# Moving SBUF buffers by 32 and by 864 bytes in a transformer block on one core

## The chip, the cores and the metric

The kernel runs on 1 core of one Trainium2 chip. The metric is the device time in microseconds of one execution; less is better. Before the change the median of 3 runs is 1734.61 us (1730.53 to 1741.16).

## What is computed

One transformer block with conditioning, on x of 32 sequences x 128 tokens x 576 features, all in float32:

```python
mod = silu(c) @ ada_w.T + ada_b
shift_msa, scale_msa, gate_msa, shift_mlp, scale_mlp, gate_mlp = split(mod, 6)   # both gates through tanh
h = modulate(rmsnorm(x, g1, D), scale_msa, shift_msa)
qkv = h @ qkv_w.T + qkv_b                      # 16 heads of 36
q, k = rmsnorm(q, qg, 36) * 36 ** -0.5, rmsnorm(k, kg, 36)
o = softmax(q @ k.T) @ v
x = x + gate_msa * (o @ proj_w.T + proj_b)
h2 = modulate(rmsnorm(x, g2, D), scale_mlp, shift_mlp)
m = gelu(h2 @ fc1_w.T + fc1_b) @ fc2_w.T + fc2_b    # hidden size 2304
x = x + gate_mlp * m
```

## The kernel before

The float32 products are made from split operands: each operand is a part "hi" in the type float32r and a rest "lo", and a product is the sum hi x hi, hi x lo, lo x hi, three matmuls accumulating in PSUM. A contraction over 576 features takes 4 blocks of 128 and a last one that holds the remaining 64 twice, so one output tile takes 14 matmuls.

Attention (`attention_stage`) runs over 32 sequences, and in each over 4 groups g of 4 heads. Per group the QKV product (L661, function `qkv`) streams 432 columns of the weights wq_hi, wq_lo, wq_x, wq_y, with blocks of h_hi and h_lo as the weights in the array (the stationary operand); then come transposes of stack (L673), scores (L681), transposes of the probabilities (L691), and products with v (L697, L699). Per sequence the output projection (L722) streams wp beside ot_hi and ot_lo. The sequences are pipelined; the order of each engine is written out by hand.

The MLP (`mlp_stage`) has two parts. The first product (L1567, `fc1_tile`) runs over 9 blocks of sequences (2, 2, then 4 each), and in each over 9 steps n and 2 halves t: 14 matmuls, each streaming 256 columns (blocks 0 and 1) or 512 (blocks 2 to 8) of the normed input, with a 128 x 128 block of the weights w1 as the stationary operand. Block 0 reads h2_hi and h2_lo, the later ones hb_hi and hb_lo, two buffers in turn. GELU (L1589, ACT) and sums (L1599 to L1602, DVE) follow, and the results g go to DRAM. The second product (L1780, and L1739 for the last steps) runs over 16 pairs of sequences by a scheme with 7 products for a 2 x 2 block product: in each pair 9 steps k, and in each step 7 x 3 = 21 matmuls that stream 288 columns of w2_hi or w2_lo, beside blocks of a_hi (three buffers, k modulo 3) and a_lo (six slots, in turn). Its a operands come from DRAM by DMA (SP's queue), are completed by DVE (L1910) and split by ACT (L1832) and DVE (L1916).

For each matmul TensorE runs a weight load of its stationary operand (PEld) and the matmul itself (PE). The load for the next matmul lies beside the running one.

SBUF addresses come from two places. Attention's tiles are allocated one behind the other by `sb(name, shape, dt)`, each rounded up to a multiple of 32 bytes. The MLP's tiles lie at computed addresses, over attention's memory, by the class `Places`: w1, then the first two w2 buffers, g, x, tail_hi, small vectors (`small`, L133), then `w2_back` (L135) for a third w2 buffer, and behind it `h(1)` and `h(0)` (L138), each 20480 bytes. In `mlp_stage` the list `h_at` takes these; hb_hi and hb_lo lie there, and once the first product is done the fourth w2 buffer, a_hi_1, a_hi_2, a_lo_4, a_lo_5, c, p1, u2, u3 and u4.

Of the kernel before, what the change touches and what calls it, by code (L numbers as in the profile page):

```python
# [24 lines left out]
F32 = mybir.dt.float32  # L25
# [7 lines left out]
P = 128  # L33
# [28 lines left out]
def build(nc, x, cond_t, g1, g2, qkv_wt, qkv_b, qg, kg, proj_wt, proj_b,  # L62
# [10 lines left out]
    with ExitStack() as whole:  # L73
        def keep_sb(name, shape, dt):
            return whole.enter_context(nc.sbuf_tensor(name, shape, dt))

        def next_at():
            return (nc.sbuf_base + 31) // 32 * 32


        coef = keep_sb("coef", [P, 4, KT, B], F32)
        ident = keep_sb("ident", [P, P], F32)
        minus_half = keep_sb("minus_half", [P, 2 * HG], F32)

        h2_at = [next_at()]
        h2_hi = keep_sb("h2_hi", [P, KT, 2, T], F32R)
        h2_at.append(next_at())
        h2_lo = keep_sb("h2_lo", [P, KT, 2, T], F32R)
        early_at = next_at()
        early_pairs = [w1_pair(nc, keep_sb, n) for n in range(EARLY)]  # L90
        places = Places(next_at(), early_at, h2_at)

        def mlp(done, x_rows, x_normed, x_scratch):
            return mlp_stage(nc, whole, fc1_w, fc1_tail, fc1_bt, fc2_w, gate2_d, gb2_d, x1_d, x1g_d, g_d, out, coef,
                             ident, minus_half, h2_hi, h2_lo, early_pairs, places, done, x_rows, x_normed, x_scratch)

        attention_stage(nc, x, cond_t, g1, g2, qkv_wt, qkv_b, qg, kg, proj_wt, proj_b, fc2_b, ada_wt, ada_b,
                        fc1_w, fc1_tail, gate1_d, gate2_d, gb2_d, x1_d, coef, ident, minus_half,
                        h2_hi, h2_lo, early_pairs, places, mlp)
# [3 lines left out]
class Places:  # L103
# [29 lines left out]
        return self.tail() + self.C  # L133

    def w2_back(self):  # L135
        return self.small() + 160

    def h(self, i):  # L138
        return self.w2_back() + self.W2 + (1 - i) * self.H
# [96 lines left out]
def attention_stage(nc, x, cond_t, g1, g2, qkv_wt, qkv_b, qg, kg, proj_wt, proj_b, fc2_b, ada_wt, ada_b,  # L236
# [3 lines left out]
    with ExitStack() as ctx, ExitStack() as memory:  # L240
        def sb(name, shape, dt):
            return memory.enter_context(nc.sbuf_tensor(name, shape, dt))
# [31 lines left out]
        xss = sb("xss", [P, 1], F32)  # L274
        xr = sb("xr", [P, 2], F32)
        xn = sb("xn", [P, DX], F32)
        h = sb("h", [P, DX], F32)
        h_hi = sb("h_hi", [P, 2, DX], F32R)
        h_lo = sb("h_lo", [P, DX], F32R)
# [1794 lines left out]
```

## Time and profile before

| | |
|---|---|
| median of 3 runs | 1734.61 us |
| profiled execution | 1734.3 us, span on the core 1732.5 us |
| mean granted TensorE clock | 0.994 |
| PE busy | 1697.6 us, 98% |
| PEld (weight loads) busy | 1540.6 us, 89% |
| DVE / ACT / POOL busy | 1139.4 / 957.7 / 504.8 us |
| moved by DMA | 244.04 MB |

The span is what lies between the first and the last instruction on the core. PE is TensorE's matmuls, DVE is VectorE, ACT ScalarE, POOL GpSimd. A matmul's busy time reaches into that of the next, since they are pipelined, so the spacing of matmuls is read from their starts. Attention runs to about 810 us, the first MLP product to about 1318 us, the second to the end.

### The profile page before, as it was taken

The numbers are of one execution on the slowest core, as the hardware profiler recorded it, in microseconds if no ns is written. First come the engines' busy times: TensorE is split into PE (matmuls) and PEld (weight loads), VectorE is DVE, ScalarE is ACT, GpSimd is POOL, SyncE is SP. The second block draws the span as 40 slices with busy tenths as digits, with TensorE's granted clock in tenths as the row PEclk, the third lists the DMA queues.
The fourth block names the chain that finished last, engine by engine and source line by source line (L and its number), as shares of the span: only waits on it lengthen the run. The fifth ranks groups of instructions, "written<-read, shape, count | busy, mean of one in ns | idle before, by whom it ended". The sixth has DMA issues, their size and how long they took to land.

```text
span 1732.5 us, 35575 instructions
## 1 busy us (share of the span) xinstructions
PE 1697.6 (98%) x11672; PEld 1540.6 (89%) x11672; DVE 1139.4 (66%) x2724; ACT 957.7 (55%) x2165; POOL 504.8 (29%) x740
## 2 busy tenths in 40 slices
PE   6999999999999999999999999999999999999998
PEld 3799999999999999998998888888888999999998
DVE  4788888888888888887633433432336666766676
ACT  4777777777777777776754434443434333333332
POOL 1355555565555555554011111111000000000000
PEclk8999999999999999999999999999999999999999
DMA  9501111111011111023546676666356676666665
GB/s 257 159 29 55 37 45 54 54 54 54 33 49 54 54 54 48 34 70 110 183 167 225 219 241 229 231 224 230 132 186 205 206 221 202 208 218 205 200 217 178
DMA packets 111443, 244.04 MB, mean 141 GB/s; under 512 B 12160, under 2 KB 27276, under 8 KB 111376
## 3 DMA queue, kind: packets, MB, share of 16 engines
q1 hardware_dynamic: 111376, 243.17, 43.7%
q8 instruction: 39, 0.64, 0.1%
q14 instruction: 28, 0.23, 0.0%
HBM read 157.97 MB, written 85.16 MB: 140 GB/s over the span
## 4 chain that ended last, share of the span: by engine, by line
PE 94%; DVE 2%; DMA 1%; ACT 1%; SPq 1%; issue 1%; DVEq 0%; ACTq 0%
PE acc L1567 27%; PE acc L1780 22%; PE q_ps L661 20%; PE y_ps L722 7%; PE pt_ps L691 3%; PE ts_ps L681 3%; PE ts_ps L673 2%; PE tk_ps L673 2%; PE o_ps L697 1%; PE y_ps L599 1%; PE y_ps L641 1%; PE y_ps L709 1%; PE acc L1718 1%; PE o_ps L699 1%; DMA ada<-ada_b_dram 1%
## 5 line engine op out<-in xcount | busy, mean ns | idle before, releaser
L1303 POOL TENSOR_TENSOR rpow<-ssg,minus_half 128x8 f32<-128x8 f32 x128 | 221.9, 1734 | 320.6 <-DVE ssg L1200 320.6
L1780 PE MATMUL acc<-w_hi,a_hi 128*128 128x288 f32 x987 | 292.9, 297 | 4.0 <-DVE a_lo L1916 3.8
L1780 PE MATMUL acc<-w_hi,a_lo 128*128 128x288 f32 x987 | 291.4, 295 | 0.0
L1780 PE MATMUL acc<-w_lo,a_hi 128*128 128x288 f32 x987 | 291.1, 295 | 0.0
L1832 ACT ACTIVATE a_hi<-a_lo_raw 128x896 fp32r<-128x896 f32 x144 | 137.0, 952 | 218.1 <-PE acc L1780 217.3
L1589 ACT ACTIVATE g<-acc,fc_b 128x512 f32<-128x512 f32 (+1 forms) x162 | 101.9, 639 | 247.4 <-PE acc L1567 241.6
L897 ACT ACTIVATE pr<-ts_ps,neg_max 128x128 f32<-128x128 f32 x512 | 145.5, 367 | 97.5 <-DVE neg_max L1151 97.4
L1780 PEld LDWEIGHTS acc<-w_hi,a_hi 128*128 128x128 f32 x987 | 185.9, 188 | 7.6 <-issue 4.4
L1599 DVE TENSOR_TENSOR g<-g 128x256 f32<-128x256 f32 (+1 forms) x81 | 31.9, 394 | 237.9 <-ACT g L1589 237.9
L1780 PEld LDWEIGHTS acc<-w_lo,a_hi 128*128 128x128 f32 x987 | 185.7, 188 | 0.0
L1780 PEld LDWEIGHTS acc<-w_hi,a_lo 128*128 128x128 f32 x987 | 185.7, 188 | 0.0
L1916 DVE TENSOR_TENSOR a_lo<-a_lo_raw,a_hi 128x896 fp32r<-128x896 f32 x144 | 156.5, 1087 | 16.8 <-ACT a_hi L1832 15.9
L1567 PE MATMUL acc<-hb_hi,w_hi 128*128 128x512 f32 (+1 forms) x576 | 152.0, 386 | 0.3 <-DVE hb_lo L1890 0.3
L1567 PE MATMUL acc<-hb_hi,w_lo 128*128 128x512 f32 (+1 forms) x576 | 150.0, 382 | 0.0
L1567 PE MATMUL acc<-hb_lo,w_hi 128*128 128x512 f32 (+1 forms) x576 | 149.8, 382 | 0.0
L661 PE MATMUL q_ps<-wq_lo,h_hi 128*128 128x432 f32 x512 | 149.5, 374 | 0.0
L1140 DVE SCALAR_TENSOR_TENSOR pt_lo<-pt_ps,pt_hi 128x512 f16<-128x512 f32 x128 | 87.6, 684 | 81.5 <-ACT pt_hi L905 81.5
L661 PE MATMUL q_ps<-wq_hi,h_hi 128*128 128x432 f32 x512 | 132.3, 380 | 7.5 <-DVE wq_x L1028 6.6
L1567 PEld LDWEIGHTS acc<-hb_lo,w_hi 128*128 128x128 f32 x576 | 104.9, 189 | 22.8
L1567 PEld LDWEIGHTS acc<-hb_hi,w_lo 128*128 128x128 f32 x576 | 104.8, 188 | 22.8
L947 ACT ACTIVATE qs<-ts_ps 108x512 fp32r<-108x512 f32 x128 | 76.6, 598 | 84.3 <-PE ts_ps L673 84.3
L1567 PEld LDWEIGHTS acc<-hb_hi,w_hi 128*128 128x128 f32 x576 | 102.6, 188 | 21.7 <-DVE hb_lo L1890 0.5
(202 smaller groups left out, 3868.7 us busy)
## 6 DMA issues: line engine op xcount, KB each, us to landing
a_lo_raw<-gelu_sums SPq DMA_DIRECT2D x144, 384.0 KB, 3.3
gelu_sums<-g SPq DMA_DIRECT2D x63, 768.0 KB, 4.0
xin<-x_dram SPq DMA_DIRECT2D x32, 288.0 KB, 2.9
xres<-x_dram SPq DMA_DIRECT2D x32, 288.0 KB, 3.2
gate<-gate_msa_rows SPq DMA_DIRECT2D x32, 288.0 KB, 4.0
x_after_attention<-x SPq DMA_DIRECT2D x32, 288.0 KB, 2.1
row<-x_after_attention SPq DMA_DIRECT2D x32, 288.0 KB, 4.4
bias<-gated_fc_bias_rows SPq DMA_DIRECT2D x32, 288.0 KB, 4.7
```

Of the source, the lines that this page charges most:

```text
L661: ins = nc.tensor.matmul(q_ps[:, g % 2, 0:GC], a[:, k * P:(k + 1) * P], mov, start=(n == 0), stop=(n == 13))
L673: ins = nc.tensor.transpose(dst[0:ST, i * T:(i + 1) * T].bitcast(F32R), stack[:, c:c + ST], ident_r[:, :])
L722: ins = nc.tensor.matmul(y_ps[:, c, 0:NH], a[:, k * P:(k + 1) * P], mov, start=(n == 0), stop=(n == 13))
L897: nc.scalar.activation(pr[:, i * T:(i + 1) * T], ts_ps[:, i * T:(i + 1) * T], ACT.Exp, bias=neg_max[:, i:i + 1]).then_inc(exp_done, 1)
L947: nc.scalar.activation(qs[0:ST, :], ts_ps[0:ST, :], ACT.Copy).then_inc(stack_read, 1)
L1140: nc.vector.scalar_tensor_tensor(out=pt_lo[:, :], in0=pt_ps[:, :], scalar=P_SCALE, in1=pt_hi[:, :], op0=ALU.mult, op1=ALU.subtract).then_i ...
L1303: nc.gpsimd.tensor_tensor(rpow[:, :], ssg[:, :], minus_half[:, :], ALU.pow).then_inc(qk_pow, 1)
L1567: ins = nc.tensor.matmul(dst, w, a, start=(i == 0), stop=(i == len(passes) - 1))
L1589: nc.scalar.activation(g[q % 2][:, 0:pairs, 2 * t:2 * t + 2, :].rearrange("p a s t -> p a (s t)"), banks_of(blk, n)[t].rearrange("p (a s) ...
L1780: ins = nc.tensor.matmul(acc[:, bank, 0:NH], a[:, s, :], w[:, s, :], start=(k == 0 and j == 0), stop=(k == MP - 1 and j == 2))
L1832: nc.scalar.activation(a_hi[k % 3][:, :, :], a_f[s][:, :, :], ACT.Copy).then_inc(a_hi_made, 1)
L1916: nc.vector.tensor_tensor(a_lo[s][:, :, :], a_f[s][:, :, :], a_hi[k % 3][:, :, :].bitcast(F32), ALU.subtract).then_inc(a_split, 1)
```

## The change

Two constants of the layout change; the added tile `spacer` is read and written by nothing.

```diff
     def w2_back(self):
-        return self.small() + 160
+        return self.small() + 1024
@@
         xn = sb("xn", [P, DX], F32)
+        spacer = sb("spacer", [P, 8], F32)
         h = sb("h", [P, DX], F32)
```

All attention tiles from h on (h, h_hi, h_lo, o, ot_hi, ot_lo, xres, gate1, gated, x1, gb2_stage, sq, ss, ssg, rpow, rqk, qk, stack, v, v_rest, qs, ks, neg_max, pr, pt_hi, pt_lo, rden, o_sum, zero) lie 32 bytes higher; all MLP tiles from w2_back on lie 864 bytes higher. No other tile moves. The instructions, their operands' shapes, their waits and their order are the same on every engine. Byte addresses within a partition of the matmuls' operands in the built program (in brackets: modulo 256):

| tile | before | after |
|---|---|---|
| wq_hi, wq_lo, wp_hi, wp_lo | 48288, 75936, 117408, 126624 (160 each) | the same |
| h_hi, h_lo | 180416, 185536 (192) | 180448, 185568 (224) |
| ot_hi, ot_lo | 190656, 193216 (192) | 190688, 193248 (224) |
| stack | 209728 (64) | 209760 (96) |
| ident_r | 172416 (128) | the same |
| qs, ks | 217280, 219328 (192) | 217312, 219360 (224) |
| h2_hi, h2_lo | 19616, 24736 (160) | the same |
| w1_hi_2, and all other w1 tiles | 48288 (160 each) | the same |
| hb_hi_0, hb_lo_0, hb_hi_1, hb_lo_1 | 207424, 217664, 186944, 197184 (64) | 208288, 218528, 187808, 198048 (160) |
| w2_lo_2, w2_lo_3 | 170816, 186944 (64) | 171680, 187808 (160) |
| w2_hi_2, w2_hi_3 | 178880, 195008 (192) | 179744, 195872 (32) |
| the other w2_lo; w2_hi | (160); (32) | the same |
| a_hi_0; a_hi_1, a_hi_2 | 19616 (160); 203072, 211008 (64) | 19616 (160); 203936, 211872 (160) |
| a_lo_0 to a_lo_3; a_lo_4, a_lo_5 | (160); 207424, 214592 (64) | (160); 208288, 215456 (160) |

Within these tiles a contraction block of 128 columns is 512 bytes, one product's slice of w2 1152 bytes, a group's columns of wq 1728 bytes.

## Rows read from the trace of the kernel before

**Rows 1.** The page: span and instructions; busy time of PE and PEld.
```profile
span 1732.5 us, 35575 instructions
PE 1697.6 (98%) x11672; PEld 1540.6 (89%) x11672; DVE 1139.4 (66%) x2724; ACT 957.7 (55%) x2165; POOL 504.8 (29%) x740
```

**Rows 2.** The page: the chain that ended last, share of the span by engine.
```profile
PE 94%; DVE 2%; DMA 1%; ACT 1%; SPq 1%; issue 1%; DVEq 0%; ACTq 0%
```

**Rows 3.** Busy time by stretch (us): attention, first MLP product, second.
```profile
core 0: us, PE busy (x) PEld busy (x) DVE busy (x) ACT busy (x) POOL busy (x), PEclk, DMA share, GB/s
400.00:600.00 200.00, 199.68 (x1600) 186.72 (x1599) 167.79 (x464) 145.46 (x396) 117.06 (x179) 1.00 0.16 53
1000.00:1240.00 240.00, 240.00 (x1069) 193.98 (x1068) 79.06 (x177) 99.69 (x195) 40.00 (x37) 1.00 0.65 220
1500.00:1700.00 200.00, 199.98 (x1495) 198.41 (x1495) 135.41 (x229) 69.78 (x78) 0.00 (x0) 1.00 0.68 209
```

**Rows 4.** Groups by line and form on PE; columns as in the first row.
```profile
line engine op names shapes xcount | busy us, mean ns | idle before us <-releasers
L1780 PE MATMUL acc<-w_hi,a_hi 128*128 128x288 f32 x987 | 292.9, 297 | 4.0 <-DVE a_lo L1916 3.8
...
L1567 PE MATMUL acc<-hb_hi,w_hi 128*128 128x512 f32 x504 | 140.3, 400 | 0.3 <-DVE hb_lo L1890 0.3
...
L661 PE MATMUL q_ps<-wq_hi,h_hi 128*128 128x432 f32 x512 | 132.3, 380 | 7.5 <-DVE wq_x L1028 6.6
...
L1567 PE MATMUL acc<-hb_hi,w_hi 128*128 128x256 f32 x72 | 11.7, 284 | 0.0
```

**Rows 5.** Timeline, PE: tiles of 256 columns, end of block 0, start of block 1.
```profile
start us, us, engine line op out<-in xcount [idle before <-releaser]
856.42 0.64 PE L1567 MATMUL acc<-h_hi,w_hi 128*128 128x256 f32 x4
...
859.78 0.63 PE L1567 MATMUL acc<-hb_hi,w_hi 128*128 128x256 f32 x4
...
863.07 0.40 PE L1567 MATMUL acc<-hb_hi,w_hi 128*128 128x256 f32 x2
```

**Rows 6.** Timeline, PE: starts of two successive tiles of 512 columns.
```profile
1000.85 0.40 PE L1567 MATMUL acc<-hb_hi,w_hi 128*128 128x512 f32 x1
...
1004.13 1.10 PE L1567 MATMUL acc<-hb_hi,w_hi 128*128 128x512 f32 x4
```

**Rows 7.** Timeline, PE: QKV of one sequence, groups 0 to 3, passes with h_lo.
```profile
401.44 0.95 PE L661 MATMUL q_ps<-wq_hi,h_lo 128*128 128x432 f32 x4
402.23 0.36 PE L661 MATMUL q_ps<-wq_y,h_lo 128*128 128x432 f32 x1
...
408.03 0.94 PE L661 MATMUL q_ps<-wq_hi,h_lo 128*128 128x432 f32 x4
408.80 0.35 PE L661 MATMUL q_ps<-wq_y,h_lo 128*128 128x432 f32 x1
...
414.54 0.96 PE L661 MATMUL q_ps<-wq_hi,h_lo 128*128 128x432 f32 x4
415.33 0.36 PE L661 MATMUL q_ps<-wq_y,h_lo 128*128 128x432 f32 x1
...
419.74 0.95 PE L661 MATMUL q_ps<-wq_hi,h_lo 128*128 128x432 f32 x4
420.52 0.36 PE L661 MATMUL q_ps<-wq_y,h_lo 128*128 128x432 f32 x1
```

**Rows 8.** Timeline, PE: starts of steps of the second MLP product.
```profile
1491.63 0.29 PE L1780 MATMUL acc<-w_hi,a_hi 128*128 128x288 f32 x1
...
1494.39 0.29 PE L1780 MATMUL acc<-w_hi,a_hi 128*128 128x288 f32 x1
...
1503.00 0.30 PE L1780 MATMUL acc<-w_hi,a_hi 128*128 128x288 f32 x1
...
1516.94 0.29 PE L1780 MATMUL acc<-w_hi,a_hi 128*128 128x288 f32 x1
...
1519.74 0.30 PE L1780 MATMUL acc<-w_hi,a_hi 128*128 128x288 f32 x1
```

**Rows 9.** By tile a_hi: duration ns min/median/max, first and last start us, forms.
```profile
L1832 ACT ACTIVATE a_hi<-a_lo_raw x144: 931/953/957, 1312.6 to 1719.7; 128x896 fp32r<-128x896 f32 x144
L1916 DVE TENSOR_TENSOR a_lo<-a_lo_raw,a_hi x144: 1079/1085/1094, 1316.2 to 1720.7; 128x896 fp32r<-128x896 f32 x144
```

## Prediction

> **What bounds the kernel now.** I read the page first. TensorE (PE) is busy for 1697.6 of 1732.5 us and its weight loads (PEld) for 1540.6 [rows 1], and the chain that ended last is PE for 94% of the span [rows 2]. The view by stretches says the same of each stage: in attention 199.68 of 200 us are PE's, in the first MLP product 240.00 of 240, in the second 199.98 of 200, at a granted clock of 1.00, the higher of its two levels, 2.4 GHz [rows 3]. VectorE (DVE), ScalarE (ACT) and the DMA engines have slack in all three. So what the change can do, it does through the spacing of matmuls, and the durations in the grouped view are no spacing: a matmul of 288 columns lasts 297 ns there [rows 4], while the timeline starts one every 0.13 us [rows 8]. I take every price from starts in the timeline.
>
> Four kinds of matmul fill most of the span. Counted from the loops: L1567 with 512 columns, 7 blocks x 9 steps x 2 x 14 = 1764; L1567 with 256 columns from hb (block 1), 9 x 2 x 14 = 252; L1780 and L1739, 16 pairs x 9 x 21 = 3024; L661, 32 x 4 x 14 = 1792. Block 1's first products, 72 of the 252, and the 987 and 512 in the groups agree [rows 4].
>
> **What the change does, part by part.** No instruction comes, goes or moves: each engine has the same instructions with the same waits in the same order. Only addresses change. The moved operands of the split products (h, ot, stack, hb, some of w2 and a) start at multiples of 64 bytes; both shifts, 32 and 864 = 13 x 64 + 32, put them 32 past one. wq, wp, w1 and the other w2 and a tiles lie there already. So the point is the distance between what a matmul streams and the weights that are loaded beside it, those of the next matmul. I call "distance" the streamed operand's address minus the loaded operand's, modulo 256.
>
> *First MLP product, L1567.* From block 1 on it streams hb (before: 64 modulo 256) beside weights w1 (160): distance 160. After: 0. Block 0 has distance 0 already (h2 and w1 both at 160), and it stands right beside block 1, with the same 256 columns, the same loop, no wait between them. Its last two tiles of 14 matmuls start at 856.42 and end at 859.78: 3.36 / 28 = 120.0 ns each; the next two, of block 1, end at 863.07: 3.29 / 28 = 117.5 ns [rows 5]. So distance 0 costs 2.5 ns a matmul there, or 2.1%. With 512 columns and distance 160 a tile takes 1004.13 - 1000.85 = 3.28 us, 234.3 ns each [rows 6]; no row has 512 columns at distance 0. Each matmul has one weight load of 128 columns whatever it streams, so I take the 2.5 ns per matmul: (1764 + 252) x 2.5 = +5.0 us. Upper end, 2.1% of the time: 1764 x 0.2343 + 252 x 0.1175 = 443 us, +9.3 us. Lower end from the best spacing per streamed column that any row shows, 192.5 ns for 432 columns [rows 7], 0.446 ns against 234.3 / 512 = 0.458: 2.6% of 443 us, -11.5 us.
>
> The Trainium skill says on its page "TensorE: Matmul & The Clock Gate", section "Step-by-step: what each phase is for", that TensorE reads streamed operand and weights through two independent ports, so that loading the next weights takes nothing from the running matmul. By that rule distances are indifferent and this term is 0 us. The trace speaks against it in a small way: 120.0 and 117.5 ns side by side.
>
> *Second MLP product, L1780.* Today its tiles are mixed: of w2 and a, those in the moved region (w2_2, w2_3, a_hi_1, a_hi_2, a_lo_4, a_lo_5) at multiples of 64, the others not. After, every operand is at 32 past a multiple of 64 and all distances are 0 or 128. Two kinds of step have that already, those of w2_6 with a_hi_0 and a_lo_0, or with a_hi_0 and a_lo_3: 21 matmuls in 1494.39 - 1491.63 = 2.76 us (131.4 ns) and in 1519.74 - 1516.94 = 2.80 us (133.3 ns). The five steps before the second, k = 1 to 5, take 1516.94 - 1503.00 = 13.94 us for 105 matmuls, 132.8 ns [rows 8]; one of them, w2_2 with a_hi_2 and a_lo_5, has distances 0 and 128 too, the others are mixed. (The steps of w2_0 hold a wait for PSUM and are left out.) Mean of the two unmixed ones 132.4: -0.4 x 3024 = -1.2 us. Ends: all at 131.4, -4.2 us; all at 133.3, +1.5 us.
>
> *QKV product, L661.* It streams wq beside h_hi and h_lo. wq does not move; h_hi and h_lo (192 modulo 256) go to 224. The group's column offset of 1728 bytes makes the distance differ by group: 224, 160, 96 and 32 for g = 0 to 3, after the change 192, 128, 64 and 0 (a contraction block further is 27 x 256 bytes in wq and 512 in h, so it changes nothing). Four matmuls from h_lo take 0.79, 0.77, 0.79 and 0.78 us, that is 197.5, 192.5, 197.5 and 195 ns [rows 7]. The new distances lie between the old ones; halfway values are 195, 195, 196.25 and 196.25, mean 195.6, and the mean now is 195.6. So 0. Ends: every group at 192.5, -3.1 x 1792 = -5.6 us, or at 197.5, +1.9 x 1792 = +3.4 us.
>
> *Output projection (896 matmuls) and the transposes of stack (1024).* Distances shift by 32 too; nothing tells which way. I take 0 and, as ends, the 2.5 ns of L1567 either way: 2.2 us and 2.6 us. Scores (L681) and probability products (L697, L699) have both operands moved by 32, so their distance stays: 0. The fp32 transposes against ident get 0 as well, inside that end.
>
> *The other engines.* Six slots of a_lo are read in turn by L1916, two of them at multiples of 64 and four not, and its 144 instructions all lie between 1079 and 1094 ns; ACT's L1832 writes three a_hi buffers, one at 32 past a multiple of 64 and two at one, in 931 to 957 ns, median 953 [rows 9]. So a start at 0 or 32 modulo 64 is worth nothing measurable there, 0 us, and these engines hide under PE anyway. If that cover went, 1% of L1832 would be 1.4 us.
>
> Sum: +5.0 - 1.2 = +3.8 us on the profiled execution's own 1734.3 us (span 1732.5 and 1.8 around it), 1738 us. That execution lies 0.3 us below the median of the three timed ones, 1734.61, which themselves spread from 1730.53 to 1741.16. All ends together: -11.5 - 4.2 - 5.6 - 2.2 - 2.6 = -26 us, and +9.3 + 1.5 + 3.4 + 2.2 + 2.6 = +19 us. About 1% (17 us) is what a measurement of this kernel can tell from no change.
>
> **The rivals.** *No effect.* The spacing depends on something else that differs between block 0 and block 1, such as how the starts fall against some regular event, and distance is indifferent. For it: distances 224 and 96 give the same 197.5 ns. Against it: four groups of the same loop differ by up to 5 ns though they run alike. Time 1734 us. The two-port rule of the Trainium skill's TensorE page leads to the same time; rows 5 speak against it.
>
> *Slower.* Distance 0 is a state in which stream and load meet at every step, and its cost grows with the columns streamed. Place: L1567 from block 1 on; it decides if a tile of 14 with 512 columns takes 3.35 us in place of 3.28. Price: +9.3 us there, and if attention's new distances, multiples of 64, do the same, 2.1% of 1792 x 0.1956 = 351 us, +7.4 us, with +1.5 in L1780: 1734.3 + 18.2 = 1752.5 us. For it: the 120.0 ns of block 0 repeats tile after tile. Against: L1780 at distances 0 and 128 is not slow.
>
> *Faster.* With long streams distance 0 turns out the cheap state, as the quicker of the two unmixed steps (131.4 ns) hints: L1567 at 0.446 ns a column, -11.5, and L1780 at 131.4, -4.2: 1718.6 us. Against it: block 0.
>
> *Another engine becomes the bound,* because its moved operands get slower. Rows 9 speak against it, and PE waited for nothing in the three stretches. I price it at up to +5 us: 1739 us.
>
> **How the numbers follow.** Chances: my forecast (up by some 0 to 8 us) 0.50; no effect 0.22; slower 0.15; faster 0.11; another engine 0.02. The likeliest case gives 1738 us. Range 1727 to 1748: it takes the forecast and no effect whole with the spread of the timed runs (about 5 us either way), and about half of either outer case. More than 1% slower (above 1752) is half of the slower rival, 0.08; more than 1% faster (below 1717) somewhat under half of the faster one, 0.05; the rest, 0.87, is within 1%.
>
> **What would show it.** Right: block 1's tiles of 256 columns go from 117.5 to 120.0 ns a matmul; those of 512 columns from 3.28 to about 3.31 us; L1780's steps lie between 2.76 and 2.80 us; L661's four groups change places but keep their mean; block 0, L681 and the other engines' durations stay. Wrong: a 512-column tile under 3.25 or over 3.35 us, L661's mean off by over 2 ns, or waits of PE in the middle of a stage.

## The result and the profile after

| | before | after |
|---|---|---|
| median | 1734.66 us (1730.53 to 1741.16, 6 runs) | 1721.04 us (1719.16 to 1724.2, 6 runs) |
| profiled execution: time, span | 1734.3, 1732.5 us | 1719.16, 1717.4 us |
| PE busy / PEld busy | 1697.6 / 1540.6 us | 1684.5 / 1537.9 us |

The ratio is 0.9919 with an interval of 0.9898 to 0.9941: the changed kernel is 0.8% faster, and its time lies 6 us below the range of the prediction (1727 to 1748). The page answers to [rows 1] and [rows 2]: the same instructions, PE as the bound as before, and 13.1 us less of PE's busy time.

```profile
span 1717.4 us, 35575 instructions
...
PE 1684.5 (98%) x11672; PEld 1537.9 (90%) x11672; DVE 1140.1 (66%) x2724; ACT 958.0 (56%) x2165; POOL 505.1 (29%) x740
...
PE 94%; DVE 2%; ACT 1%; DMA 1%; issue 1%; SPq 1%; DVEq 0%; ACTq 0%
```

All lines of the changed kernel behind the spacer stand one lower: L1567 is L1568 now, L1780 is L1781, L661 is L662. The busy time by stretch, with the columns of [rows 3]:

```profile
400.00:600.00 200.00, 199.79 (x1608) 187.05 (x1607) 168.55 (x466) 145.15 (x395) 116.37 (x180) 1.00 0.16 53
1000.00:1240.00 240.00, 240.00 (x1099) 198.88 (x1098) 82.50 (x182) 102.69 (x203) 39.29 (x38) 1.00 0.65 222
1500.00:1700.00 200.00, 199.99 (x1502) 198.48 (x1501) 135.78 (x232) 71.08 (x80) 0.00 (x0) 1.00 0.69 212
```

PE is busy nearly all the time in both kernels, at the same granted clock of 1.00, so the busy share tells nothing; the count does. In 240 us of the first MLP product PE runs 1099 matmuls where it ran 1069 [rows 3], 2.8% more. In attention it is 1608 for 1600, in the second product 1502 for 1495; attention's window holds matmuls of many lengths, and its count is a coarse measure.

The timeline of PE after the change has the prices: QKV, the last tile of block 0 but one, tiles of block 1, two tiles of 512 columns, the first matmul of the second product, and marks 21 matmuls apart in it.

```profile
400.25 0.94 PE L662 MATMUL q_ps<-wq_hi,h_lo 128*128 128x432 f32 x4
401.03 0.35 PE L662 MATMUL q_ps<-wq_y,h_lo 128*128 128x432 f32 x1
...
854.04 0.64 PE L1568 MATMUL acc<-h_hi,w_hi 128*128 128x256 f32 x4
...
855.72 0.64 PE L1568 MATMUL acc<-h_hi,w_hi 128*128 128x256 f32 x4
...
857.56 0.71 PE L1568 MATMUL acc<-hb_hi,w_hi 128*128 128x256 f32 x4
...
859.31 0.64 PE L1568 MATMUL acc<-hb_hi,w_hi 128*128 128x256 f32 x4
...
860.99 0.64 PE L1568 MATMUL acc<-hb_hi,w_hi 128*128 128x256 f32 x4
...
993.10 1.07 PE L1568 MATMUL acc<-hb_hi,w_hi 128*128 128x512 f32 x4
...
996.27 1.07 PE L1568 MATMUL acc<-hb_hi,w_hi 128*128 128x512 f32 x4
...
1304.72 0.29 PE L1781 MATMUL acc<-w_hi,a_hi 128*128 128x288 f32 x1
...
1487.65 0.29 PE L1781 MATMUL acc<-w_hi,a_hi 128*128 128x288 f32 x1
...
1490.39 0.29 PE L1781 MATMUL acc<-w_hi,a_hi 128*128 128x288 f32 x1
...
1493.17 0.29 PE L1781 MATMUL acc<-w_hi,a_hi 128*128 128x288 f32 x1
```

The same first matmul of the second product in the kernel before:

```profile
1318.35 0.29 PE L1780 MATMUL acc<-w_hi,a_hi 128*128 128x288 f32 x1
```

Three stages follow from these starts. Block 1 begins at 857.56 instead of 859.78 us [rows 5]: 2.2 us less in attention and block 0, of which the experiments below bear out about 1.4. From there to the second product it takes 1304.72 - 857.56 = 447.16 us instead of 1318.35 - 859.78 = 458.57: **11.4 us gained in the first MLP product.** From there to the end of the span it is 412.68 instead of 414.15 us, 1.5 gained. Together 15.1 us, the whole difference of the spans. The medians lie 13.6 us apart; the execution profiled after the change is the quickest of its six.

In the first product a tile of 14 matmuls with 512 columns takes 996.27 - 993.10 = 3.17 us, 226.7 ns each (also the mean over the trace, without the tiles beside transposes), against 3.28 us and 234.3 ns [rows 6]. Tiles of 256 columns take 1.68 us, 120.0 ns each, in block 0 and now in block 1 too, where they took 117.5 [rows 5].

### The profile page after: what moved, and what is told of

It reads as the page before. It is cut to its first block, busy times and chain, and to the rows that moved or that the text cites. A ratio compares the mean times of both kernels' runs of the same rounds, so it can differ in the third digit from the quotient of the medians.

```text
span 1717.4 us, 35575 instructions
## 1 busy us (share of the span) xinstructions
PE 1684.5 (98%) x11672; PEld 1537.9 (90%) x11672; DVE 1140.1 (66%) x2724; ACT 958.0 (56%) x2165; POOL 505.1 (29%) x740
## 4 chain that ended last, share of the span: by engine, by line
PE 94%; DVE 2%; ACT 1%; DMA 1%; issue 1%; SPq 1%; DVEq 0%; ACTq 0%
PE acc L1568 27%; PE acc L1781 22%; PE q_ps L662 20%; PE y_ps L723 7%; PE pt_ps L692 3%; PE ts_ps L682 3%; PE ts_ps L674 2%; PE tk_ps L674 2%; PE o_ps L698 2%; PE y_ps L600 1%; PE y_ps L642 1%; PE y_ps L710 1%; PE o_ps L700 1%; PE acc L1719 1%; DMA ada<-ada_b_dram 1%
## 5 line engine op out<-in xcount | busy, mean ns | idle before, releaser
L1781 PE MATMUL acc<-w_hi,a_hi 128*128 128x288 f32 x987 | 293.5, 297 | 4.0 <-DVE a_lo L1917 3.8
L1781 PE MATMUL acc<-w_lo,a_hi 128*128 128x288 f32 x987 | 290.4, 294 | 0.0
L1781 PE MATMUL acc<-w_hi,a_lo 128*128 128x288 f32 x987 | 290.1, 294 | 0.0
L1781 PEld LDWEIGHTS acc<-w_hi,a_hi 128*128 128x128 f32 x987 | 185.5, 188 | 7.7 <-issue 4.4
L1781 PEld LDWEIGHTS acc<-w_lo,a_hi 128*128 128x128 f32 x987 | 185.8, 188 | 0.0
L1781 PEld LDWEIGHTS acc<-w_hi,a_lo 128*128 128x128 f32 x987 | 185.8, 188 | 0.0
L1568 PE MATMUL acc<-hb_hi,w_hi 128*128 128x512 f32 (+1 forms) x576 | 149.4, 381 | 0.2 <-DVE hb_lo L1891 0.2
L662 PE MATMUL q_ps<-wq_lo,h_hi 128*128 128x432 f32 x512 | 149.5, 374 | 0.0
L1568 PE MATMUL acc<-hb_hi,w_lo 128*128 128x512 f32 (+1 forms) x576 | 146.6, 376 | 0.0
L1568 PE MATMUL acc<-hb_lo,w_hi 128*128 128x512 f32 (+1 forms) x576 | 146.3, 376 | 0.0
L662 PE MATMUL q_ps<-wq_hi,h_hi 128*128 128x432 f32 x512 | 132.4, 380 | 6.5 <-DVE wq_x L1029 5.8
L1568 PEld LDWEIGHTS acc<-hb_hi,w_lo 128*128 128x128 f32 x576 | 104.5, 188 | 20.1
L1568 PEld LDWEIGHTS acc<-hb_lo,w_hi 128*128 128x128 f32 x576 | 104.5, 188 | 19.8
L662 PE MATMUL q_ps<-wq_hi,h_lo 128*128 128x432 f32 x512 | 121.6, 359 | 0.0
```

What stands on the lines that cost most here:

```text
L662: ins = nc.tensor.matmul(q_ps[:, g % 2, 0:GC], a[:, k * P:(k + 1) * P], mov, start=(n == 0), stop=(n == 13))
L1568: ins = nc.tensor.matmul(dst, w, a, start=(i == 0), stop=(i == len(passes) - 1))
L1781: ins = nc.tensor.matmul(acc[:, bank, 0:NH], a[:, s, :], w[:, s, :], start=(k == 0 and j == 0), stop=(k == MP - 1 and j == 2))
```

## The experiments

"Distance" is used as in the prediction. All edits are made on the kernel before unless said otherwise. A time without a range is that of one execution; the kernel before, measured beside these runs, took 1735.29 to 1737.73 us (medians, or one execution). Spacings are worked out from starts of tiles in each kernel's own timeline, and mean those of the settled tiles, away from the transposes.

**Which part.** The first two runs make one shift each: the MLP's buffers alone (`e1_mlp_only`) and attention's alone (`e2_attention_only`).

```diff
-        return self.small() + 160
+        return self.small() + 1024
```

> The 864 bytes alone: MLP tiles from w2_back on at their new addresses, attention as before. Theory A (the distance between streamed operand and loaded weights, modulo 256, sets the spacing): 512-column tiles of the first MLP product take 3.17 us as in the changed kernel, in place of 3.28, and nearly the whole gain is here: 1734.7 - 13 = about 1722 us. Theory B (the attention shift matters, for instance through what it does to the timing of all that follows): under half of the gain, 1728 us or more.

```diff
+        spacer = sb("spacer", [P, 8], F32)
         h = sb("h", [P, DX], F32)
```

> The 32 bytes alone: attention's tiles from h on at their new addresses, the MLP as before. Theory A: first-product tiles stay at 3.28 us; attention gains 1 to 2 us, so 1733 us, not to be told from before. Theory B: over half of the gain, under 1728 us.

The MLP's shift alone gives 1720.9 us (1716.24 to 1722.64, 4 runs), ratio 0.9916 (0.989 to 0.9943), with 226.7 and 120.0 ns in the first product. Two of its tiles of 512 columns take 3.17 us each:

```profile
993.37 1.07 PE L1567 MATMUL acc<-hb_hi,w_hi 128*128 128x512 f32 x4
...
996.54 1.07 PE L1567 MATMUL acc<-hb_hi,w_hi 128*128 128x512 f32 x4
```

Attention's shift alone gives 1734.23 us (1731.33 to 1737.28, 10 runs), ratio 0.9988 (0.9975 to 1.0001), with tiles of 512 columns at 3.28 us as before:

```profile
997.08 1.09 PE L1568 MATMUL acc<-hb_hi,w_hi 128*128 128x512 f32 x4
...
1000.36 1.09 PE L1568 MATMUL acc<-hb_hi,w_hi 128*128 128x512 f32 x4
```

So nearly the whole gain is the MLP's. What attention's shift gives, about 1 us by the medians, lies inside the interval, but the traces tell it. From the first QKV matmul of the third sequence to that of the thirty-first, all at a granted clock of 1.00, it takes 665.3 us in `e2_attention_only` and 665.5 in the changed kernel. It takes 667.0 in the kernel before and 666.3 to 667.1 in the seven other runs whose attention tiles lie as before: about 1.4 us gained. QKV's mean spacing goes from 196.6 to 196.1 ns there and the output projection's from 133.3 to 132.1. The start of block 1 alone would not show this. It comes at 854.74 us in `e1_mlp_only`, 5 us earlier than before with the same attention, in part because the third sequence begins anywhere from 87.7 to 93.7 us; the granted clock up to there is between 0.93 and 0.96.

The stretch from block 1 to the second product does not vary like that. It takes 458.6 us in `e2_attention_only` and 447.1 in `e1_mlp_only`, as before and after the change.

**Is it the distance, or the start itself?** `e3_mlp_256` moves the MLP's buffers by 96 bytes instead of 864, which gives the same remainder modulo 256. `e4_all_up_96` moves every tile of attention and MLP behind h2 by 96 bytes, weights included, so that hb starts where it does after the change (160) but the distance stays 160. `e5_both_at_64` leaves hb at 64, where it was, and puts the weights at 64 too: distance 0.

```diff
-        return self.small() + 160
+        return self.small() + 256
```

> MLP tiles up by 96 bytes in place of 864 (w2_back at small + 256): the same distance 0 modulo 256, other address bits above. Theory A: 512-column tiles of the first product take 3.17 us and 256-column matmuls 120.0 ns, as with 864. Rival (864 matters in itself, by address bits above 256, or by which end of SBUF the tiles reach): another spacing, 3.28 us if the gain was due to the higher bits.

```diff
+        spacer = keep_sb("spacer", [P, 24], F32)
```

> 96 bytes of space ahead of the first w1 tiles, no other edit: w1 goes from 160 to 0 modulo 256 and hb from 64 to 160, where the changed kernel has it. The distance stays 160 for blocks 1 to 8; for block 0, whose h2 does not move, it goes from 0 to 160. Theory A: 512-column tiles stay at 3.28 us, and block 0's tiles of 256 columns fall from 120.0 to about 117.5 ns a matmul. Rival (hb's own start, 32 past a multiple of 64 or 160 modulo 256, is what pays): 3.17 us.

```diff
+        spacer = keep_sb("spacer", [P, 40], F32)
...
-        return self.small() + 160
+        return self.small() + 256
```

> 160 bytes of space ahead of the first w1 tiles, and w2_back at small + 256: w1 lies at 64 modulo 256 and hb at 64, where hb was before the change; no large operand of the first product from block 1 on is at 160. Distance 0 for blocks 1 to 8, 96 for block 0. Theory A (distance alone): 512-column tiles take 3.17 us as in the changed kernel, block 1 locks at 120.0 ns. Rival (hb's start at 160, or all operands at 32 past a multiple of 64, is what pays): 3.28 us.

The times are 1719.11, 1736.24 and 1722.43 us: both kernels with distance 0 have the gain, the one with distance 160 has not. From block 1 to the second product they take 447.1, 458.6 and 447.2 us. The timeline of the kernel with everything 96 bytes up shows both sides, two tiles of block 0 and then two of 512 columns:

```profile
846.88 0.63 PE L1568 MATMUL acc<-h_hi,w_hi 128*128 128x256 f32 x4
...
848.52 0.63 PE L1568 MATMUL acc<-h_hi,w_hi 128*128 128x256 f32 x4
...
998.70 1.09 PE L1568 MATMUL acc<-hb_hi,w_hi 128*128 128x512 f32 x4
...
1001.98 1.09 PE L1568 MATMUL acc<-hb_hi,w_hi 128*128 128x512 f32 x4
```

The tile of 512 columns stays at 3.28 us although hb starts at the changed kernel's remainder. Block 0, whose weights moved away from h2, falls from 120.0 ns to 1.64 / 14 = 117.1 here (117 to 119 over its settled tiles). With both operands at 64 two tiles take 3.17 us each:

```profile
998.54 1.07 PE L1568 MATMUL acc<-hb_hi,w_hi 128*128 128x512 f32 x4
...
1001.71 1.07 PE L1568 MATMUL acc<-hb_hi,w_hi 128*128 128x512 f32 x4
```

So in the first product it is the distance, modulo 256; neither operand's own start does it, and the higher bits of the 864 bytes are indifferent.

**Which distances?** `e6_dist_64`, `e7_dist_128` and, after them, `e12_dist_32` put hb at other remainders, by small() + 320, + 384 and + 288 in the same line.

> Before, with w2_back at small + 320: distance 64 in the first product, hb at 224 modulo 256. If equal position modulo 64 is enough, 512-column tiles take 3.17 us and 256-column matmuls settle at 120.0 ns; if the distance modulo 256 counts, another spacing, by the QKV rows of the changed kernel (197 ns at distance 64 against 195.8 at 0) between 3.18 and 3.28 us.

> Before, with w2_back at small + 384: distance 128 in the first product, hb at 32 modulo 256. If the distance matters modulo 128 only, 3.17 us for a 512-column tile, as at 0; if modulo 256, another spacing: the 288-column rows give 133.1 ns at 128 against 131.1 at 0, so 3.20 to 3.28 us.

> Before, with w2_back at small + 288: distance 32 in the first product, hb at 192 modulo 256. From the runs so far (512 columns: 226.7 ns at 0, 229 at 64, 233 at 128, 234.3 at 160) a smooth dependence gives 227 to 229 ns and a tile of 3.18 to 3.21 us; if only multiples of 64 are good, 233 ns or more and 3.27 us.

| distance | time, us | block 1 to second product, us | 512 columns, ns a matmul | 256 columns (block 1), ns |
|---|---|---|---|---|
| 0 (after) | 1721.04 (median) | 447.2 | 226.7 | 120.0 |
| 32 | 1732.41 | 457.0 | 233.3 | 116.7 |
| 64 | 1722.5 | 449.8 | 228.9 | 117.8 |
| 128 | 1729.81 | 456.4 | 232.7 | 119.3 |
| 160 (before) | 1734.66 (median) | 458.6 | 234.3 | 117.5 |

So neither the remainder modulo 64 nor that modulo 128 decides: distances 64 and 128 both miss the 226.7 ns of distance 0.

Two starts each from the kernel at distance 64 (3.20 us a tile) and at distance 128 (3.27):

```profile
995.81 1.08 PE L1567 MATMUL acc<-hb_hi,w_hi 128*128 128x512 f32 x4
...
999.01 1.08 PE L1567 MATMUL acc<-hb_hi,w_hi 128*128 128x512 f32 x4
```

```profile
996.93 1.10 PE L1567 MATMUL acc<-hb_hi,w_hi 128*128 128x512 f32 x4
...
1000.20 1.10 PE L1567 MATMUL acc<-hb_hi,w_hi 128*128 128x512 f32 x4
```

And at distance 32, with 256 columns and with 512:

```profile
861.01 0.63 PE L1567 MATMUL acc<-hb_hi,w_hi 128*128 128x256 f32 x4
...
862.64 0.63 PE L1567 MATMUL acc<-hb_hi,w_hi 128*128 128x256 f32 x4
...
996.66 1.09 PE L1567 MATMUL acc<-hb_hi,w_hi 128*128 128x512 f32 x4
...
999.92 1.10 PE L1567 MATMUL acc<-hb_hi,w_hi 128*128 128x512 f32 x4
```

Distance 32 was meant to ask if the cost grows smoothly from 0 to 64, which wanted 227 to 229 ns at 512 columns. It is 233.3: the dependence is not smooth. It is also not one order for all widths. Distance 32 is the quickest of the five with 256 columns (1.63 / 14 = 116.4 in these rows) and costs about as much as 128 with 512.

**Does the width decide which is better?** `e9_cols384_0` (on the changed kernel) and `e10_cols384_160` (on the kernel before) let the 12 middle matmuls of each tile in blocks 2 to 8 stream 384 of their 512 columns, so nearly a quarter of those blocks' sums is left out.

```diff
-            ins = nc.tensor.matmul(dst, w, a, start=(i == 0), stop=(i == len(passes) - 1))
+            part = blk >= 2 and 0 < i < len(passes) - 1
+            ins = nc.tensor.matmul(dst[:, 0:384] if part else dst, w, a[:, 0:3, :] if part else a,
+                                   start=(i == 0), stop=(i == len(passes) - 1))
```

> The changed kernel (distance 0) with, in blocks 2 to 8 of the first product, the 12 middle matmuls of each 14 streaming 384 columns in place of 512; the last quarter of these sums is left out. Theory E (at distance 0 a matmul takes its columns at 2.4 GHz plus a fixed 13.3 ns, as 120.0 = 106.7 + 13.3 and 226.7 = 213.3 + 13.3): 160.0 + 13.3 = 173.3 ns a matmul, settled. Rival F (the excess grows with the columns everywhere, and 226.7 was a lucky end of its swing): about 160 x 1.098 = 175.7 ns, with a swing.

> The kernel before (distance 160) with the same 384 columns, the last quarter of the sums left out. Theory E: at distance 160 the excess grows with the columns (10.8 ns at 256, 21 ns at 512), so about 160.0 + 15.8 = 175.8 ns a matmul, with a swing from one to the next. Rival (distance 0 is just better for long streams): over 178 ns.

At distance 0, then at distance 160, four matmuls of 384 columns and the one after them:

```profile
1001.30 0.85 PE L1569 MATMUL acc<-hb_lo,w_hi 128*128 128x384 f32 x4
1001.99 0.39 PE L1569 MATMUL acc<-hb_lo,w_x 128*128 128x512 f32 x1
```

```profile
1001.07 0.86 PE L1568 MATMUL acc<-hb_lo,w_hi 128*128 128x384 f32 x4
1001.76 0.39 PE L1568 MATMUL acc<-hb_lo,w_x 128*128 128x512 f32 x1
```

Both take 0.69 us, and by the end of a tile single starts settle at 173.3 ns in both. After the matmul of 512 columns that opens each tile, the first three of 384 take 176 to 182 ns at distance 0 and 175 to 176 at distance 160, so over all of them distance 160 is the quicker: 173.9 ns against 174.6. The times, 1653.4 and 1655.55 us, are no closer comparison, since PE waits for other engines at times in these two. At distance 0 the settled value is what a fixed addition gives. At distance 160 an addition in proportion to the columns wanted 175.8 ns, which did not come: there the addition does not grow evenly with the width.

**Is it the weight load?** `e8_half_load_0` (on the changed kernel) and `e11_half_load_160` (on the kernel before) let the same 12 matmuls load 64 of their 128 weight columns and write 64 of 128 rows, so nearly half of those blocks' sums is left out.

```diff
-            ins = nc.tensor.matmul(dst, w, a, start=(i == 0), stop=(i == len(passes) - 1))
+            half = blk >= 2 and 0 < i < len(passes) - 1
+            ins = nc.tensor.matmul(dst[0:64] if half else dst, w[:, 0:64] if half else w, a,
+                                   start=(i == 0), stop=(i == len(passes) - 1))
```

> The changed kernel (distance 0) with, in blocks 2 to 8 of the first product, the 12 middle matmuls of each 14 loading only 64 of the 128 weight columns and writing 64 of 128 output rows; half of these sums is left out. The streamed columns stay 512. Theory C (the 13.3 ns above 512 cycles at 2.4 GHz belong to the weight load beside the stream): half the load, half the excess, 213.3 + 6.7 = 220.0 ns a matmul. Rival (the excess belongs to the matmul or its stream): 226.7 ns as before.

> The kernel before (distance 160) with half the weight columns in the 12 middle matmuls, as was done at distance 0, where it raised the spacing from 226.7 to 230 ns; half of these sums is left out. If the load beside the stream sets the excess at distance 160, the spacing falls from 234.3 to about 224 ns; if the two only fall into step or not, it comes out near the 230 ns of distance 0 with half loads.

Two tiles at distance 0 with half loads:

```profile
993.22 1.07 PE L1569 MATMUL acc<-hb_hi,w_hi 128*128 128x512 f32 x4
...
999.66 1.07 PE L1569 MATMUL acc<-hb_hi,w_hi 128*128 128x512 f32 x4
```

At distance 0 they take 6.44 / 28 = 230.0 ns a matmul, slower than with full loads, against expectations of 220.0 and 226.7; at distance 160 some 229, against 224 if the load set the cost and 230 if the two only fall into step or not. The times are 1723.33 and 1724.26 us. With half the load the two distances nearly agree, and single starts swing, between 224 and 236 ns at distance 0 and for the most part between 225 and 235 at 160. So "half the load, half the cost" is wrong, and distance 0 gives 226.7 ns only with load and output in full. The edit halves the rows that are written too, and no run separates the two, so that it is the load that takes part is likely but not shown.

**Does QKV follow the same rule?** Its four groups have four distances, because a group's 432 columns are 1728 bytes. `e13_groups_160` and `e14_groups_96`, both on the changed kernel, space wq's groups 448 columns apart (seven times 256 bytes), so that all groups share one distance: 160 with a spacer of 16 floats instead of 8, 96 with one of 32. The core of the first one's edit; the loads of wq and of its bias row follow the new spacing.

```diff
+GP = 448
...
-        wq_hi = sb("wq_hi", [P, KF, 3 * D], F32R)
+        wq_hi = sb("wq_hi", [P, KF, G * GP], F32R)
...
-        spacer = sb("spacer", [P, 8], F32)
+        spacer = sb("spacer", [P, 16], F32)
...
-                    mov = w[:, g * GC:(g + 1) * GC] if k == KF else w[:, k, g * GC:(g + 1) * GC]
+                    mov = w[:, g * GP:g * GP + GC] if k == KF else w[:, k, g * GP:g * GP + GC]
```

> The changed kernel with the four groups of wq padded from 432 to 448 columns (stride 1792 = 7 x 256 bytes) and the spacer at 64 bytes, so that every QKV matmul has distance 160, which only group 1 had before; first product at distance 0 as in the changed kernel. Theory G (a matmul either settles at 13.3 ns above its columns at 2.4 GHz, or swings around some 10% above; for 432 columns 193.3 against about 197, and which of the two happens is set by the distance): the four matmuls with h_lo take 0.77 to 0.78 us in every group, mean of the QKV matmuls 196.3 to about 194, -4 us against the changed kernel: 1717 us, ratio to before 0.990. Rival H (group 1's 193 ns came from its neighbours in time, its PSUM bank or what other engines did): groups 0, 2 and 3 stay at 196 to 198 ns, 1721 us.

> The same padded layout with the spacer at 128 bytes: every QKV matmul at distance 96, where group 2 had 198.8 ns on average. Theory G: all groups at 197 to 199.5 ns, the mean near 198.5: +8 us against the run at distance 160. Rival H: no difference to that run.

Four matmuls from h_lo and the start behind them, in the sequence of [rows 7]. First comes group 0 with all groups at distance 160, 0.77 us where it took 0.79, then group 1 with all at 96, 0.80 us where it took 0.77:

```profile
401.23 0.94 PE L668 MATMUL q_ps<-wq_hi,h_lo 128*128 128x432 f32 x4
402.00 0.35 PE L668 MATMUL q_ps<-wq_y,h_lo 128*128 128x432 f32 x1
```

```profile
408.49 0.96 PE L668 MATMUL q_ps<-wq_hi,h_lo 128*128 128x432 f32 x4
409.29 0.36 PE L668 MATMUL q_ps<-wq_y,h_lo 128*128 128x432 f32 x1
```

| QKV, mean ns a matmul | group 0 | 1 | 2 | 3 | all |
|---|---|---|---|---|---|
| before (224, 160, 96, 32) | 197.7 | 194.5 | 198.1 | 196.2 | 196.6 |
| after (192, 128, 64, 0) | 196.5 | 195.4 | 197.3 | 195.9 | 196.3 |
| all at 160 | 194.9 | 194.9 | 194.9 | 196.0 | 195.2 |
| all at 96 | 198.1 | 198.6 | 197.9 | 199.1 | 198.5 |

These are means of starts under 230 ns apart. A group's spacing goes mainly with its distance and not with its place: at 160 three groups run within 0.4 ns of group 1 before, at 96 all within 1 ns of group 2 before. In the sequence of [rows 7], behind the first start, groups 1 and 2 at 96 repeat group 2 before to within 1 ns, start by start. Group 3 stays about 1 ns above the others at 160, so place is not quite nothing. The kernel at 160 takes 1718.21 us (1717.81 to 1721.69, 4 runs), ratio to before 0.9899 (0.9882 to 0.9915); the one at 96 takes 1723.22 us (1718.71 to 1728.11, 5 runs), 0.9929 (0.9904 to 0.9954). Worked out from the means they should lie 3.3 ns x 1792 = 5.9 us apart; the medians lie 5.0 apart. The kernel at 160 has the lowest median of all that compute the whole block, but its interval overlaps that of the changed kernel, and QKV's mean stayed above the expected 194 ns.

Nor do the traces show it to be quicker. From the third to the thirty-first sequence it takes 665.3 us, the changed kernel 665.5 and the one at 96 takes 668.5: only 3.1 us between the two, and nearly nothing between 160 and the change. The edits move ot, stack and the tiles behind them too, not h alone. QKV gains 2.3 us in this stretch against the changed kernel, but the output projection goes back from 132.0 to 133.2 ns a matmul, 1.1 us, and the transposes, the scores and the products with v take most of the rest.

## Why the prediction missed, step by step

**The step that failed** is the price of the first product: "Each matmul has one weight load of 128 columns whatever it streams, so I take the 2.5 ns per matmul". It gave +5.0 us for 2016 matmuls. The 252 with 256 columns did what it says, 117.5 to 120.0 ns. The 1764 with 512 columns went the other way, 234.3 to 226.7 ns. At distance 0 the 256 columns more cost 226.7 - 120.0 = 106.7 ns, 0.417 ns a column, which is one cycle at 2.4 GHz, the level granted here. Taken at that price, 256 columns are 106.7 ns and 512 are 213.3, and both widths settle at 13.3 ns above their columns. At distance 160 the addition is 10.8 ns with 256 columns but 21.0 with 512. The mistake was to take a difference that depends on the width for one that goes with each load. A row with 256 columns priced 512 with the wrong sign: distance 0 costs 2.5 ns at one width and saves 7.6 at the other.

If all tiles were settled that would be 1764 x -7.6 = -13.4 us, and +0.6 for 256 columns. But the first of four tiles, right behind the fp32 transposes, gains only about half as much (3.31 us for 3.36, from starts at 989.79 and 993.10 now, 994.21 and 997.57 before): about 0.055 us less on 31 tiles, 1.7 us. That leaves some -11.1 us; measured is -11.4.

**The rival that came true** is the one called "Faster". It had distance 0 as cheap for long streams, and its -11.5 us for L1567 is what was measured within 0.1. That is luck in good part: its price a column was read from QKV's group 1, which streams at distance 160 and not 0, and it let the 256 columns gain as well. Its -4.2 us for L1780 was too much. It had a chance of 0.11, and its 1718.6 us fell outside a range that was cut at half of it. The argument against it was block 0 alone, the same transfer from 256 to 512 columns that failed in the sum.

**The two-port rule.** With the same instructions and only addresses moved, 512 columns take 226.7, 228.9 or 234.3 ns at distances 0, 64 and 160. The Trainium skill, on its page "TensorE: Matmul & The Clock Gate", section "Step-by-step: what each phase is for", has the streamed operand and the weights read through two independent ports, so that loading the next weights takes no SBUF read bandwidth from the running matmul. The prediction took it to make distances indifferent, as one of its rivals; these spacings differ by up to 7.6 ns. Whether the ports themselves or something else between load and stream does it, no run here shows.

**What came as predicted.** That only spacing could change: counts, waits and the chain are as before, and ACT's and DVE's durations did not move, as the two tile rows that answer to [rows 9] show.

```profile
L1833 ACT ACTIVATE a_hi<-a_lo_raw x144: 929/954/957, 1299.2 to 1704.5; 128x896 fp32r<-128x896 f32 x144
L1917 DVE TENSOR_TENSOR a_lo<-a_lo_raw,a_hi x144: 1079/1085/1094, 1302.8 to 1705.5; 128x896 fp32r<-128x896 f32 x144
```

The second product was to gain 1.2 us, with 21 matmuls in 2.76 to 2.80 us; it gained 1.5, with 2.74 and 2.78 us in the rows above (mean over the stage 132.15 ns, before 132.7). QKV was to keep its mean: 196.6 to 196.3 ns, -0.6 us, inside its ends of -5.6 and +3.4, though single groups lie up to 1.5 ns off the halfway values. The output projection, taken at 0 with ends of 2.2, gained about 1.1 us: a small miss, in a term for which no row told the sign. Against the sum of +3.8 us the span shows -15.1: 18.9 us apart, 16.4 of them in the first product (-11.4 for +5.0) and 2.5 in these small terms and in what attention varies by from one execution to the next. The prediction's own sign, "a 512-column tile under 3.25" us, is the one that the trace shows.

## What to carry to other kernels

Where PE is the bound and every matmul loads its own weights, the address of the streamed tile against that of the loaded one, modulo 256 bytes, was worth up to 3% of such a stage here; a few bytes of padding try it, and the remainders have to be tried at the very width that the stage streams, since the order of the distances is different at 256, 432 and 512 columns. A shift can help one product and cost another, as it did the output projection in `e13_groups_160`. A price read at one width is not to be carried to another without a row there, least of all with its sign. When a busy engine shows no gap in either kernel, count the instructions in a fixed stretch or take the differences of starts.

## What was not expected of the hardware

- Single starts show two ways of running. Either the spacing settles at 13.3 ns above the columns (120.0 at 256, 173.3 at 384, 193.3 at 432, 226.7 at 512), which is 32 cycles at 2.4 GHz; or it swings from one matmul to the next and has a mean of its own. At distance 128, for example, the 512-column matmuls of some tiles alternate between about 229 and 238 ns.
- Swinging mostly takes less time than settled at 256 columns (116.7 to 118.7 against 120.0; in block 0 of `e5_both_at_64`, at distance 96, it takes 120.0 too) and more at 432 (198.5 on average at distance 96, where many starts at distance 160 settle at 193.3) and at 512 (228.9 to 234.3 against 226.7).
- A shorter weight load (134 ns a record instead of 188), with half the rows written, did not make distance 0 quicker but ended the settling, 226.7 to 230.0 ns.
- Which distances settle depends on the width: 0 at 256 and 512 columns, 160 at 432, both at 384. At distance 128 block 1's tiles of 256 columns do both, 118.5 to 119 ns in its first tiles and 120.0 in its last. The cause inside the chip was not found; all of it is a description of spacings.
